# One product of 272 columns per token tile for stage two's logits, latents and beta

**Profile.** The page is one execution under the profiler, slowest core; times in us unless marked ns, Lnnn a source line. Parts: engine busy times, 40 slices in busy tenths (PEclk is TensorE's granted clock), DMA queues, the critical chain, the costliest instruction groups (busy, mean ns, idle before and its releaser), DMA issues.

```text
span 434.9 us, 6478 instructions; the slowest of 8 cores (429.9 to 434.9 us)
## 1 busy us (share of the span) xinstructions
PE 402.5 (93%) x2332; PEld 267.5 (62%) x2332; DVE 291.2 (67%) x486; ACT 258.5 (59%) x592; POOL 235.6 (54%) x132
## 2 busy tenths in 40 slices
PE   8989779679999889999989999998999999899997
PEld 4423355447768476775867886445464457687786
DVE  5653678899899998989898696811562034843541
ACT  1868566578687786868788784433363442633322
POOL 0373294895897999979799992300330014231520
PEclk9987989999999999999999989999999999999999
DMA  7610205233044430101629352000000000000000
GB/s 217 180 48 2 52 24 153 101 88 119 11 126 157 134 121 26 37 8 32 98 85 284 100 199 82 1 2 0 0 2 0 0 0 2 2 0 14 14 2 24
DMA packets 17110, 27.69 MB, mean 64 GB/s; under 512 B 1895, under 2 KB 11942, under 8 KB 17078
## 3 DMA queue, kind: packets, MB, share of 16 engines
q1 hardware_dynamic: 17078, 27.27, 21.6%
HBM read 25.66 MB, written 0.56 MB: 60 GB/s over the span
## 4 chain that ended last, share of the span: by engine, by line
PE 71%; DVE 14%; ACT 7%; issue 3%; POOL 3%; DMA 2%; DVEq 0%; ACTq 0%; POOLq 0%; SPq 0%
PE ps L1742 34%; PE ps L599 31%; DVE one_st L1210 4%; PE ps L608 3%; DVE one_y L1168 2%; ACT one_sm L856 2%; DMA one_brow<-rows_b 2%; PE ps L722 1%; POOL one_st L1450 1%; DVE one_nmax L1286 1%; DVE one_st L1128 1%; PE ps L1750 1%; POOL one_qk L1440 1%; DVE one_qk L1128 1%; DVE one_ssq L1273 1%
## 5 line engine op out<-in xcount | busy, mean ns | idle before, releaser
L1450 POOL TENSOR_TENSOR one_st<-one_brow,one_xa 128x1024 f32<-128x1024 f32 x32 | 75.2, 2356 | 12.4 <-DMA one_brow<-rows_b 8.7
L1210 DVE TENSOR_TENSOR_SCAN one_st<-ps,one_st 128x512 f32<-128x512 f32 x64 | 74.5, 1205 | 1.6 <-ACT ps L856 1.6
L1465 POOL TENSOR_TENSOR one_y<-one_y,one_st 128x1024 f32<-128x1024 f32 x29 | 68.4, 2361 | 1.9 <-DVE one_st L1128 1.9
L599 PE MATMUL ps<-one_wqkv,one_hT 128*128 128x512 f32 x96 | 48.8, 635 | 4.0 <-ACT one_sm L856 4.0
L599 PE MATMUL ps<-one_hid,one_w 128*128 128x128 f32 (+1 forms) x384 | 46.7, 282 | 0.9 <-ACT one_hid L856 0.9
L599 PEld LDWEIGHTS ps<-one_hid,one_w 128*128 128x128 f32 (+1 forms) x384 | 45.0, 185 | 4.1 <-issue 1.7
L856 ACT ACTIVATE ps<-one_dt 128x512 f32<-128x512 f32 x64 | 36.6, 603 | 7.3 <-DVE one_st L1210 7.3
L242 ACT ACT_TABLE_LOAD x26 | 33.4, 1283 | 5.6 <-PE ps L1742 3.9
L856 ACT ACTIVATE one_sm<-ps,one_nmax 128x256 f32<-128x256 f32 (+1 forms) x64 | 27.6, 458 | 15.2 <-DVE one_nmax L1286 15.2
L1128 DVE TENSOR_TENSOR one_st<-one_st,ps 128x1024 f32<-128x1024 f32 x29 | 35.0, 1208 | 0.1
L2170 POOL TENSOR_TENSOR two_ogg<-two_og,two_gate 128x512 f32<-128x512 f32 x8 | 11.9, 1498 | 38.3 <-DVE two_og L2022 38.3
(11 more groups left out here) (221 smaller groups left out, 849.4 us busy)
## 6 DMA issues: line engine op xcount, KB each, us to landing
one_brow<-rows_b SPq DMA_DIRECT2D x16, 256.0 KB, 3.8
one_wqkv<-in_L_ffn_wqkv SPq DMA_DIRECT2D x2, 1536.0 KB, 10.3
one_w<-in_L_ffn_w SPq DMA_DIRECT2D x2, 1364.0 KB
one_w<-in_L_ffn_w SPq DMA_DIRECT2D x2, 640.0 KB
one_in_w<-in_L_attn_in_w SPq DMA_DIRECT2D x1, 1024.0 KB, 8.6
one_wo<-in_L_ffn_wo SPq DMA_DIRECT2D x2, 512.0 KB, 5.4
two_wq<-in_L_attn_Wq SPq DMA_DIRECT2D x1, 1024.0 KB, 7.1
two_w1t<-in_W_turned SPq DMA_DIRECT2D x1, 1024.0 KB, 9.6
```

The source lines that it names most:

```text
L599: return pe.matmul(out, lhsT, rhs, start=first, stop=last)
L1210: nc.vector.tensor_tensor_scan(s, decay[:, i % 2, :], s, 0.0, ALU.mult, ALU.add).then_inc(scanned, 1)
L1450: nc.gpsimd.tensor_tensor(st[:, slot:slot + 2, :], row, xa[:, 2 * half:2 * half + 2, :], ALU.mult)\
L1465: nc.gpsimd.tensor_tensor(rows, rows, st[:, slot:slot + 2, :], ALU.add).then_inc(y_added, 1)
```

**Timings so far.**

- time, median of 3 runs: 436.85 us (434.35 to 491.99)
- profiled execution: 436.73 us
- its span, slowest core: 434.9 us (cores 429.9 to 434.9)
- granted TensorE clock, by core: 0.984 to 0.996 of full speed
- TensorE busy: 402.5 us, 93%
- VectorE busy: 291.2 us, 67%
- ScalarE busy: 258.5 us, 59%
- GpSimd busy: 235.6 us, 54%
- share of TensorE in the chain that ended last: 71%

**Task.**

```python
xn = _layernorm(x)                                   # no weights
# mixer
q, k, v = silu(x @ Wq), silu(x @ Wk), silu(x @ Wv)   # 16 heads of 64
g = sigmoid(x @ Wf - dt_bias); beta = sigmoid(x @ Wb)   # Wb: 256 x 16
# o_t = (q_t . state) * g_t ; state = A * state + beta_t * k_t v_t^T
# out = (rmsnorm(o) * sigmoid(x @ Wg + bg)) @ Wo
# feed-forward, 128 bases, the 8 largest taken
r_raw = _layernorm(x, ln_g, ln_b) @ router_W.T + router_b
alpha = softplus(clip(r_raw, -TAU, TAU))
phi, idx = top_k(alpha, 8)
Z = phi / (sum(phi) + EPS) * tanh(sum(phi))
h_lat = x @ unit_rows(raw_U)[idx].T                  # latents
dyn = (h_lat * Z) @ unit_rows(raw_V)[idx] * gamma
static = gelu(x @ W1.T) @ W2.T
```

**Modification.** The router's weight (in place, by GpSimd, scaled with ln_g), the turned basis uT and wb lie side by side in one tile of 272 columns, and one product for each token tile and feature half gives latents, beta's argument and unnormalized logits together. The logits are corrected afterwards: row sums of the scaled router weight and its product with ln_b are formed once at the end of stage one, by products whose stationary operand is a column of ln_g or ln_b broadcast to 128; VectorE then subtracts mean times row sum, multiplies by the inverse deviation, and adds the bias. zn, nT and their steps are gone. ScalarE copies the first 144 columns of each side product out, and applies the sigmoid of beta in place. The basis is turned in the middle of the queries instead of behind them.

```diff
--- before.py
+++ after.py
@@ -56,6 +56,7 @@
 
 NB, FF, TOPK, TAU, UNIT_EPS = 128, 1024, 8, 10.0, 1e-6
 FFC = FF // P
+SIDE = NB + LH + NB
 
 
 MIXER_AT, MIXER_COLUMNS = {}, 0
@@ -324,7 +325,7 @@
         out += [(("qT",) + ahead, "act"), (("kT",) + ahead, "act")] if ahead else []
         out += [(("nT",) + ATT[g - 1], "act")] if g else []
         out += [(("wo", l, t), "dve")]
-    out += hidden(1, 2) + [(("down", 1, 2), "dve"), (("nT", 1, 3), "act")] + hidden(1, 3) + [(("out", 1), "dve"), (("down", 1, 3), "dve")]
+    out += hidden(1, 2) + [(("down", 1, 2), "dve"), (("router",), "dve"), (("nT", 1, 3), "act")] + hidden(1, 3) + [(("out", 1), "dve"), (("down", 1, 3), "dve")]
     return out
 
 
@@ -786,6 +787,17 @@
                 if f % 2 == 0:
                     FB.emptied(pe, ("h", l, t, f // 2))
                 last = mm(bank[:, 0:H], u[0:m, f, :], w2[l][0:m, f, :], f == 0, f == UC - 1)
+            close(last, FB)
+
+        def router_rows():
+
+            later.loads_done(pe, "queries", "setup")
+            bank = FB.claim(pe, ("router",))
+            for i in range(2):
+                for c in range(HC):
+                    at = i * HC + c
+                    last = mm(bank[:, i * NB:(i + 1) * NB], later.col[:, at:at + 1].to_broadcast([P, P]), later.router[:, c, :],
+                              c == 0, c == HC - 1)
             close(last, FB)
 
         pe.wait_ge(scratch_clear, 1)
@@ -831,6 +843,7 @@
             ssm_row((l, t, "D"))
         ffn_hidden(1, 2)
         ffn_down(1, 2)
+        router_rows()
         ffn_in(1, 3)
         ffn_hidden(1, 3)
         loads_done(pe, "ssm_out")
@@ -1342,6 +1355,13 @@
             dve.memset(later.tiny[:], ROOT_SCALE * 1e-5 * 1e-24)
             nc.vector.tensor_scalar(later.dtb[:], later.dtb[:], -1.0, None, ALU.mult).then_inc(later.prep["biases"], 1)
 
+        def router_rows():
+
+            bank = FB.filled(dve, ("router",))
+            later.loads_done(dve, "setup")
+            nc.vector.tensor_scalar(later.sneg[:], bank[:, 0:NB], -1.0, None, ALU.mult)
+            tt(later.rb[:], later.rb[:], bank[:, NB:2 * NB], ALU.add).then_inc(FB.emptied_sem["dve"], 1)
+
         def add_rows(key, t):
 
             if key == ("wo", 0, 0):
@@ -1512,6 +1533,9 @@
         pool.wait_ge(later.prep["unit_max"], 1)
         nc.gpsimd.tensor_tensor(later.unit[:, 0:2], later.unit[:, 2:4], later.neghalf[:, 0:2], ALU.pow)\
             .then_inc(later.prep["unit_roots"], 1)
+        FB.filled(pool, ("router",))
+        nc.gpsimd.tensor_tensor(later.router, later.router, spread(later.col[:, 0:HC], [P, HC, NB]), ALU.mult)\
+            .then_inc(later.prep["router"], 1)
 
     def add_last(dve, t):
 
@@ -1565,11 +1589,10 @@
     out = [(("xT", 0), "act"), (("xT", 1), "act")]
     for t in range(NT):
         out += pairs("k", t, "act") + ([(("xT", 2), "act"), (("xT", 3), "act")] if t == 0 else [])
-    out += [(("q", f), "act") for f in range(KC)] + [(("uT",), "act")] + [(("nT", c), "act") for c in range(HC)]
-    out += [(("r",), "dve")]
+    out += [(("q", f), "act") for f in range(KC // 2)] + [(("uT",), "act")] + [(("q", f), "act") for f in range(KC // 2, KC)]
+    out += [(("side", t), "dve") for t in range(NT)]
     for t in range(NT):
         out += pairs("v", t, "act")
-    out += [(("hl",), "dve"), (("beta",), "act")]
     out += [(("f", f), "act") for f in range(KC)] + [(("g", f), "act") for f in range(KC)]
     for f in range(FFC):
         out += [(("h", f), "act")]
@@ -1598,34 +1621,34 @@
         return ctx.enter_context(nc.semaphore("two_" + name))
 
 
-    s.wq, s.router, s.ubasis, s.vbasis, s.uT = over(
-        ["wqkv0"], ("wq", [P, HC, KD]), ("router", [P, HC, NB]), ("ubasis", [P, H]), ("vbasis", [P, H]), ("uT", [P, HC, NB]))
+    s.wq, s.ubasis, s.side = over(["wqkv0"], ("wq", [P, HC, KD]), ("ubasis", [P, H]), ("side", [P, HC, SIDE]))
+    s.uT, s.wb, s.router = (s.side[:, :, a:b] for a, b in ((0, NB), (NB, NB + LH), (NB + LH, SIDE)))
     s.w1t, s.cst = over(["w1_0"], ("w1t", [P, HC, FF]), ("cst", [P, _at - FIRST_CONST]))
     s.vt, s.rb = over(["w2_0"], ("vt", [P, KD]), ("rb", [P, NB]))
-    s.neghalf, s.wb, s.columns, s.unit, s.decay_k, s.decay_all, s.one, s.tiny = over(
-        ["w2_0"], ("neghalf", [P, NT]), ("wb", [P, HC, LH]), ("columns", [P, MIXER_COLUMNS]),
+    s.neghalf, s.vbasis, s.columns, s.unit, s.decay_k, s.decay_all, s.one, s.tiny = over(
+        ["w2_0"], ("neghalf", [P, NT]), ("vbasis", [P, H]), ("columns", [P, MIXER_COLUMNS]),
         ("unit", [P, 4]), ("decay_k", [P, LH]), ("decay_all", [P, LH // 2]), ("one", [P, 1]), ("tiny", [P, 1]))
     s.col, s.dtb, s.bgc, s.rate = (s.columns[:, at:at + n] for at, n in (MIXER_AT[i] for i in ("col", "dtb", "bgc", "rate")))
     s.decay_s, = over(["in_w"], ("decay_s", [P, LH, P]))
     s.decay_q, = over(["wo0"], ("decay_q", [P, LH // 2, P]))
     mem.rest("rest")
     s.gamma, s.qd = over(["bcr_w", "dt_w", "turned", "rest"], ("gamma", [P, H]), ("qd", [P, KC, P]))
-    s.squares = s.uT[:].rearrange("p c n -> p (c n)")
 
     s.wk, s.wv0 = over(["wqkv1"], ("wk", [P, HC, KD]), ("wv0", [P, KD]))
     s.wf, = over(["rope"], ("wf", [P, HC, KD]))
     s.wg, = over(["sm"], ("wg", [P, HC, KD]))
     s.wv1, = over(["wo1"], ("wv1", [P, KD]))
     s.wo, = over(["vv", "qT"], ("wo", [P, KC, H]))
-    s.w2t, s.beta, s.top, s.mass, s.kn, s.stat, s.mv, s.var, s.rstd = over(
-        ["w1_1"], ("w2t", [P, FFC, H]), ("beta", [P, NT, LH]), ("top", [P, NT, TOPK]),
-        ("mass", [P, 4, NT]), ("kn", [P, NT, LH]), ("stat", [P, NT, 6]), ("mv", [P, NT, 2]), ("var", [P, NT]),
-        ("rstd", [P, NT]))
+    s.w2t, s.raw = over(["w1_1"], ("w2t", [P, FFC, H]), ("raw", [P, NT, NB + LH]))
+    s.hl, s.beta = s.raw[:, :, 0:NB], s.raw[:, :, NB:]
 
     s.xn, = over(["xs"], ("xn", [P, NT, H]))
     s.zn, = over(["hT"], ("zn", [P, NT, H]))
     s.xT, = over(["brow"], ("xT", [P, HC, L]))
-    s.nT, = over(["qk"], ("nT", [P, HC, L]))
+    s.hzT, s.sneg, s.top, s.mass, s.kn, s.stat, s.mv, s.var, s.rstd = over(
+        ["qk"], ("hzT", [P, L]), ("sneg", [P, NB]), ("top", [P, NT, TOPK]), ("mass", [P, 4, NT]), ("kn", [P, NT, LH]),
+        ("stat", [P, NT, 6]), ("mv", [P, NT, 2]), ("var", [P, NT]), ("rstd", [P, NT]))
+    s.squares = s.hzT[:, 0:H]
     s.qT, = over(["xa", "dt"], ("qT", [P, KC, L]))
     s.big, = over(["st"], ("big", [P, KC, L]))
     s.k, = over(["xb", "y"], ("k", [P, NT, KD]))
@@ -1646,11 +1669,10 @@
         return w[name].rearrange("(c p) n -> p c n", p=P)
 
     s.loads = {
-        "queries": [(s.wq[:], wide("L1_attn_Wq")), (s.router[:], wide("router_turned")),
-                    (s.ubasis[:], w["L1_ffn_raw_U"]), (s.vbasis[:], w["L1_ffn_raw_V"])],
+        "queries": [(s.wq[:], wide("L1_attn_Wq")), (s.router, wide("router_turned")), (s.ubasis[:], w["L1_ffn_raw_U"])],
         "hidden": [(s.w1t[:], wide("W1_turned"))],
-        "setup": [(s.cst[:], consts[:, FIRST_CONST:_at]), (s.wb[:], wide("L1_attn_Wb")),
-                  (s.columns[:], w["mixer_columns"]),
+        "setup": [(s.cst[:], consts[:, FIRST_CONST:_at]), (s.wb, wide("L1_attn_Wb")),
+                  (s.columns[:], w["mixer_columns"]), (s.vbasis[:], w["L1_ffn_raw_V"]),
                   (s.gamma[:], w["L1_ffn_gamma"].rearrange("a b h -> (a b h)").partition_broadcast(P)),
                   (s.rb[:], w["L1_ffn_router_b"].partition_broadcast(P))],
         "keys": [(s.wk[:], wide("L1_attn_Wk")), (s.wv0[:], wide("L1_attn_Wv")[:, 0])],
@@ -1661,7 +1683,7 @@
     }
     s.loaded = {group: sem("loaded_" + group) for group in s.loads}
     s.prep = {step: sem("prep_" + step) for step in ("squares", "rate_exp", "rates", "unit_max", "unit_roots", "decays",
-                                                     "decays_masked", "biases", "basis", "wo")}
+                                                     "decays_masked", "biases", "basis", "wo", "router")}
 
     def loads_done(eng, *groups):
 
@@ -1678,17 +1700,17 @@
 
 def stage_two(nc, ctx, block, ps, before, s, result):
     ident, xi, tables = before.ident, before.xf, before.tables
-    wq, wk, wf, wg, wb, wo, w1t, w2t, router = s.wq, s.wk, s.wf, s.wg, s.wb, s.wo, s.w1t, s.w2t, s.router
+    wq, wk, wf, wg, wo, w1t, w2t = s.wq, s.wk, s.wf, s.wg, s.wo, s.w1t, s.w2t
     wv = [s.wv0, s.wv1]
     ubasis, uT, vbasis, rb, one, tiny, neghalf, col = s.ubasis, s.uT, s.vbasis, s.rb, s.one, s.tiny, s.neghalf, s.col
     decay_s, decay_q, decay_k, decay_all = s.decay_s, s.decay_q, s.decay_k, s.decay_all
-    xn, zn, xT, nT, qT, big, beta, r = s.xn, s.zn, s.xT, s.nT, s.qT, s.big, s.beta, s.r
+    xn, zn, xT, qT, big, hl, beta, r = s.xn, s.zn, s.xT, s.qT, s.big, s.hl, s.beta, s.r
     top, mass, k, v, vt, sqs, kn, kT, qd, sm = s.top, s.mass, s.k, s.v, s.vt, s.sqs, s.kn, s.kT, s.qd, s.sm
     og, ogg, osq, state, oT, stat, mv, var, rstd = s.og, s.ogg, s.osq, s.state, s.oT, s.stat, s.mv, s.var, s.rstd
     loads_done, const = s.loads_done, s.const
     rest = zn[:, :, 0:NB]
     alpha = zn[:, :, NB:2 * NB]
```

(86 more changed lines are left out.)

**Outcome.** The kernel now needs 0.94% less time.

| | before | after |
|---|---|---|
| time, median of 6 runs | 436.81 us | 432.43 us (431.85 to 433.1) |
| ratio after to before, 95% interval | | 0.9906 [0.9888, 0.9924] |
| profiled execution | 436.73 us | 432.44 us |
| its span, slowest core | 434.9 us | 430.5 us |
| mean span of the 8 cores | 431.9 us | 427.5 us |

The ratio is worth 4.1 us of 436.81, and the medians are 4.4 us apart.

What follows compares the result with a forecast made beforehand. The prediction took TensorE to bound the kernel from stage two's turned rows to its scores. From 436.85 us it took 3.8 us gained in stage two and added 0.4 us in stage one: 433.4 us, between 430.5 and 436.5.

Steps and rivals of the forecast that it cites:

- TensorE sets the end in stage two: Stage two, rows turned until scores: TensorE runs 59.25 us without a gap; what leaves it leaves the end.
- What was removed, 7.6 us: Stage two on TensorE: turning zn, wait for nT and routing products about 4.1 us, latents and beta 3.5 us.
- What was added, 3.8 us for 8 products of 272 columns: Stage two on TensorE: eight products leave 16 records of about 0.24 us each, 3.8 us together.
- Where the gain comes from: Stage two: most of the 3.8 us gain is the 1.21 us wait, the transposes, and beta.
- VectorE and ScalarE come no earlier, and eight banks take that up: Stage two: sums of k, alpha and beta no earlier, decay-gate products 3.3 us earlier; eight banks should absorb that.
- Stage one gets 0.4 us longer: Before the last nT: four products, 1.0 us, where TensorE idled 0.65 us, make it 0.3 to 0.4 us later.
- The way to slower, turned banks: Stage one: the extra product turns banks by one, last hidden products wait for VectorE; with the decay gates some 5 us.
- The other half, decay gates that run out of banks: Stage two: late beta and alpha hold ScalarE until decay gates lack banks; with the turned banks some 5 us, 438.5 us.

**Why the prediction was right.**

The prediction was 433.4 us (430.5 to 436.5) and the time 432.43 us. The main cause is what it named: TensorE bounds stage two, and the change takes work off it. Stage two got 4.27 us shorter on every core (165.45 to 161.18 us), against 3.8 predicted. The step on stage one was wrong. The total came so near with some luck: stage two gained 0.47 us more and the end of stage one 1.37 us more than forecast, and 0.80 us of that was hidden, 0.58 us by falls of the clock in the first 95 us, ahead of all that the change touches, and 0.22 us by a longer end behind the last product.

- **TensorE sets the end in stage two.** Right. The chain that ended last runs 69 us through it without a gap after the change. When each product of 272 columns was split into three of 128, 16 and 128, these products took 5.36 us instead of 3.67, and the gain over the old kernel on the same chip was 2.8 +- 0.5 us (1.7 +- 0.9 on another), where 4.27 - 1.69 = 2.6 us would be left if nothing is absorbed. Both agree with that. Times between two kernels of these experiments do not settle the 1.69 us, though: against the changed kernel with its four products in stage one nearly gone, the split one took 0.65 +- 0.45 us more on one chip and 2.1 +- 1.1 us more on the other, with clocks lowered at different places.
- **What was removed, 7.6 us.** Right: turning the second normalization's rows, the wait for ScalarE behind it and the routing products were 4.13 us, latents and beta 3.50 us.
- **What was added, 3.8 us for 8 products of 272 columns.** The trace has 3.67 us, 0.229 us a record (a product leaves two). The prediction's 0.24 came from busy times of groups, whose ends are modelled and overlap; it was close. The sum is 7.63 - 3.67 = 3.96 us.
- **Where the gain comes from.** The prediction named the wait, the transposes and beta. The split kernel divides it: merging is worth 5.36 - 3.67 = 1.69 us, the rest, 2.3 us, is the second normalization's transposes (1.04 us) and wait (1.21 us). The merging's share is about beta's own: eight products of 16 columns had taken 319.95 - 318.24 = 1.71 us, 0.107 us a record, while the latents' 128 columns took 1.78 us. By estimate those 16 columns cost 0.2 us when they ride along (16 records at the 0.20 us that lie between 272 and 512 columns, 0.229 and 0.429 us a record, for 240 columns). The Trainium skill (TensorE: Matmul & The Clock Gate, section LDWEIGHTS) puts a weight load at P/1.2 ns for P columns of the stationary operand, by estimate 107 ns for 128. By that rule a record of 16 columns costs its weight load, and the trace agrees with its 0.107 us.
- **VectorE and ScalarE come no earlier, and eight banks take that up.** Right but for half a microsecond. Counted from the start of stage two, VectorE's first sum of k came 0.65 us later than before (40.66 against 40.01 us), its alpha and ScalarE's beta 0.45 us earlier (52.64 and 54.35 against 53.09 and 54.80), and the decay-gate products 3.94 us earlier. ScalarE took the first four of these out in one go of 2.41 us, yet TensorE has no idle time before or in them; they took 13.73 us, 0.09 less than before. VectorE's longer correction (four passes of 0.35 us as the banks fill, four more in 1.13 us) cost nothing at the end.
- **Stage one gets 0.4 us longer.** Wrong, in the sign. From the last down products of tile 2 to stage two it got 0.97 us shorter (20.63 to 19.66 us, mean of 8 cores). The prediction took the 1 us of the four new products against 0.65 us of idle time (it was 1.3 us on four of the eight cores) and priced the rest at full clock. It did not look at the granted clock of what follows: before the change it fell to 1.2 GHz behind those idle times, on 8 of 8 cores, and the last 24 hidden products of stage one took 7.08 to 7.29 us; after it, it fell on none and they took 6.09 to 6.30. With the four products, their bank and VectorE's two operations left out of the changed kernel the fall was back on all four cores of an undisturbed die, at 7.14 to 7.29 us. So the gain hangs on the part in stage one, not on stage two. Where no fall was at stake that part cost 0.24 us on the cores that can be compared, somewhat less than forecast, and the products themselves cost nothing at full clock: with them replaced by 0.1 us of bf16 work the stretch took the same 19.34 us on the fastest cores. That the same part added to the old kernel makes it faster was not resolved: it took 0.2 +- 0.7 us less on one chip and 0.2 +- 0.6 us more on another, with no core that had a full clock throughout.
- **The way to slower, turned banks.** It is there in the trace and small: the last hidden products now wait up to 0.38 us for VectorE's addition of the down products. The other half, decay gates that run out of banks, did not come.
- **A step missing.** The stretch from the first scores to the first output sum got 0.22 us shorter. TensorE's wait there shrank from 1.08 us, ended by VectorE's masked scores, to 0.85 us, ended by ScalarE's kT. Why VectorE was ready earlier stays open: the stretch was as short when only the part in stage one was added to the old kernel, and with that part left out of the changed one it was short on two of the four cores of an undisturbed die.

What stays open is how much of the part in stage one is needed to hold the clock. With its four products replaced by 0.1 us of bf16 work, three of four full-clock cores kept the clock and one lost it. With all the products in, one of four lost it when the products of 272 columns were split. So neither "the idle time must be filled" nor "the order of banks did it" is shown. A clock that had been at 0.81 of full until 1 to 3 us before the last transposes did not fall on four cores even without the part, which is not explained either. Of cores that had a full clock for at least 10 us before, it fell on 14 of 14 without the part and on 1 of 12 with all of it. The Trainium skill (TensorE: Matmul & The Clock Gate, section What's actually happening) says that the monitor behind the clock runs freely of the kernel and that its effect varies by run. Cores of one run that differ fit this, and if so the 1 us is a matter of chances and not a fixed gain. In the medians it can't be told from falls elsewhere: those cost about 0.6 us more after the change in the profiled executions, at places that neither kernel changes.

**What to carry to other kernels.**

When TensorE is the limit, look for products with few columns against a full stationary operand: 16 columns cost as much as 128 (0.107 us against 0.111 us a record), and next to another weight for the same stationary operand they are nearly free. A linear correction (mean and deviation of a normalization) moved behind the product saves the transposes and their wait (2.3 us here), as long as the engine that corrects has slack, which the rows before its next use show. Before pricing an added or removed piece beside an idle time of TensorE, read the granted clock of the next microseconds: here it turned a forecast cost of 0.4 us into a gain of 1 us.

**What the runs showed of the hardware.**

The granted clock fell to 1.2 GHz behind two short waits of TensorE, of 0.65 to 1.34 us and of 0.90 us, with 0.44 us of transposes between them, on 14 of 14 cores at full clock without the part in stage one (8 before the change, 6 with the part left out). Before the change the fall came between 0.4 us before and 0.7 us after TensorE had started again on the hidden products, and the clock stayed low for about 3.4 us, nearly all of it with TensorE busy. It cost about 1.1 us: the 24 products took 7.25 us in the mean, and 6.19 us without the fall. With 1 us of products in the first of the two waits the fall did not come on 8 of 8 cores in one run, and came on 1 of 4 in another. A third granted clock, 0.81 of full, held for 4 us and longer at a time in the experiments' traces; from it too the clock fell to 0.50, on 4 of 22 cores with the four products and on 4 of 6 without the part.

A float32 record of TensorE with a full stationary operand took 0.107 us at 16 columns, 0.111 at 128, 0.229 at 272 and 0.429 at 512.
